# Softmax sums of an attention inverted by way of SyncE's DMAs instead of VectorE's transposes

**Profiler page.** One profiled execution on the slowest core, in us unless ns is written; L12 is line 12 of the kernel. 1 busy time (PEld: TensorE's weight loads), 2 busy tenths in 40 slices (PEclk: granted clock), 3 DMA queues, 4 the chain that ended last, 5 costly groups with the idle time before them and its releaser, 6 DMA issues.

```text
span 442.4 us, 7108 instructions
## 1 busy us (share of the span) xinstructions
PE 319.5 (72%) x2836; PEld 202.1 (46%) x2836; DVE 293.8 (66%) x529; ACT 179.6 (41%) x366; POOL 109.2 (25%) x158
## 2 busy tenths in 40 slices
PE   1676386990199726499946999899998999984470
PEld 0563353450046525346835655454554555543470
DVE  4684689999705386400051558888888898856677
ACT  2482347410336441000013245666666666562320
POOL 5761055995601010000000001111111111114013
PEclk9999998996599977589956579999999999998665
DMA  8600000002210000000000000000000000000000
GB/s 287 270 1 1 1 0 0 1 0 63 95 59 0 0 2 3 0 0 1 0 1 0 1 2 1 1 2 1 1 1 2 1 2 1 1 1 1 0 2 24
DMA packets 4901, 9.25 MB, mean 21 GB/s; under 512 B 2306, under 2 KB 2690, under 8 KB 4482
## 3 DMA queue, kind: packets, MB, share of 16 engines
q1 hardware_dynamic: 4868, 8.79, 5.5%
HBM read 8.51 MB, written 0.54 MB: 20 GB/s over the span
## 4 chain that ended last, share of the span: by engine, by line
PE 44%; DVE 43%; ACT 4%; issue 4%; POOL 3%; DMA 1%; SPq 0%; DVEq 0%; POOLq 0%; ACTq 0%
PE ps L1148 10%; PE ps L1122 7%; DVE negm L1586 7%; PE ps L1169 5%; PE ps L1154 3%; PE ps L1160 3%; DVE arena L1455 3%; DVE recipT L1602 2%; DVE arena L1456 2%; DVE arena L1458 2%; DVE sumsT L1596 2%; DVE arena L1435 2%; PE ps L1045 2%; DVE arena L1457 1%; DVE arena L1667 1%
## 5 line engine op out<-in xcount | busy, mean ns | idle before, releaser
L1586 DVE TENSOR_REDUCE negm<-ps 128x2 f32<-128x512 f32 x128 | 85.4, 679 | 29.2 <-PE ps L1148 28.3
L791 ACT ACTIVATE probT<-ps 128x512 f32<-128x512 f32 x128 | 69.5, 595 | 55.8 <-PE ps L1154 55.8
L1148 PE MATMUL ps<-wq,zr 32*128 32x256 f32 x512 | 87.5, 431 | 0.8 <-DVE negm L1586 0.8
L1154 PE MATMUL ps<-zmax,wq 32*128 32x256 f32 x512 | 79.2, 417 | 0.0
L1148 PEld LDWEIGHTS ps<-wq,zr 32*128 32x128 f32 x512 | 55.5, 198 | 28.5 <-DVE negm L1586 14.1
L594 POOL TENSOR_TENSOR o<-raw,recipT 128x256 f32<-128x256 f32 x32 | 23.6, 736 | 137.0 <-DVE recipT L1602 110.9
L1154 PEld LDWEIGHTS ps<-zmax,wq 32*128 32x128 f32 x512 | 49.5, 192 | 3.5 <-DVE zmax L1591 2.1
L1169 PE MATMUL ps<-probT,zp 128*32 128x256 f32 x512 | 41.0, 393 | 0.8 <-ACT raw L797 0.8
L1122 PE MATMUL ps<-u,arena 128*128 128x512 f32 (+42 forms) x128 | 31.3, 407 | 1.1 <-DVE u L1564 1.1
L1122 PEld LDWEIGHTS ps<-u,arena 128*128 128x128 f32 x128 | 21.5, 195 | 11.3 <-issue 6.3
L1567 DVE TENSOR_TENSOR sq<-ps,span 128x512 f32<-128x512 f32 x1 | 0.7, 692 | 32.9 <-PE ps L850 32.9
(11 more groups left out here) (324 smaller groups left out, 638.1 us busy)
## 6 DMA issues: line engine op xcount, KB each, us to landing
pack_p<-in_p SPq DMA_DIRECT2D x1, 1372.5 KB, 10.6
fwd<-in_fwd SPq DMA_DIRECT2D x1, 1024.0 KB, 8.5
inv<-in_inv SPq DMA_DIRECT2D x1, 1024.0 KB, 13.3
fwd<-mix_shifted SPq DMA_DIRECT2D x4, 256.0 KB
x<-mix_shifted SPq DMA_DIRECT2D x4, 256.0 KB
kq_fwd<-in_kq_fwd SPq DMA_DIRECT2D x1, 768.0 KB, 6.4
mphi<-in_mphi SPq DMA_DIRECT2D x1, 512.0 KB, 11.3
pack_c<-in_c SPq DMA_DIRECT2D x1, 351.5 KB, 4.5
```

The lines of the kernel that those rows point to most:

```text
L791: nc.scalar.activation(probT3[:, h % 8, :], ps[:, 3 + h % 3, :], ACT.Exp, scale=float(C) ** -0.5).then_inc(sem("exp3"), 1)
L1148: return mm(ps[:, h % 3, t * N:(t + 1) * N], zr[r, q // 4 * N + t * P:q // 4 * N + (t + 1) * P], wq[r, q % 8, :], start=True, stop=True, t ...
L1154: return mm(ps[:, 3 + h % 3, c * N:(c + 1) * N], wq[r, q % 8, c * P:(c + 1) * P], zmax3[r, q % 2, :], start=True, stop=True, tile_position ...
L1586: V.tensor_reduce(negm[:, h // 4 % 2, :, 32 * (h % 4)], ps[:, h % 3, :].rearrange("p (t n) -> p t n", t=2), AX_X, ALU.max, negate=True).th ...
```

**Starting point.**

| | before |
|---|---|
| time, median of 3 (us) | 443.83 |
| profiled execution: time, span (us) | 444.21, 442.4 |
| PE busy | 319.5 us, 72% |
| DVE busy | 293.8 us, 66% |
| ACT busy | 179.6 us, 41% |
| POOL busy | 109.2 us, 25% |
| attention's pipeline in the span | about 250 to 402 us |
| granted TensorE clock, 270 to 390 us | 1.00 |

**Computes.**

```python
# z: normalized tokens [256, 32]; per head h: Wq, Wk, Wv [32, 32], Wu [32, 32]
s = (z @ Wq[h]) @ (z @ Wk[h]).T / sqrt(32)        # [256, 256]
p = exp(s - s.max(axis=-1, keepdims=True))
o = (p @ z) / p.sum(axis=-1, keepdims=True)       # softmax, weights folded
y = sum over h of o @ (Wv[h] @ Wu[h]) + bu
x = x + y
```

**Patch.** For the first 28 of 32 quads, two quads together: SyncE copies the sums of the two quads (4 partitions x 512) to 64 partitions x 32 (`sums3`), DVE takes one reciprocal of 64 x 32, SyncE copies it back to 4 partitions x 512 (`inverse_rows`), and four further DMAs repeat each of these rows on 32 partitions (`recip_all`). The last four quads are inverted as before. ACT writes the weighed tokens straight into `o3` (12 buffers instead of 8; `raw3` is gone) and POOL scales them in place. The output rows of a batch are made eight slots later, those of the last two batches in slots 69 and 71.

```diff
-WEIGHED3, OUT3 = LAG + 2, LAG + 12
+WEIGHED3 = LAG + 2
+OUT_SLOTS = [8 * b + LAG + 20 for b in range(B - 2)] + [PAIRS + 5, PAIRS + 7]
+MOVED = QUADS3 - 4
...
+            for m in range(MOVED // 2):
+                half, row = slice(64 * (m % 2), 64 * (m % 2) + 64), o3[0:P:32, 2 * m % 12:2 * m % 12 + 2, :]
+                sp.wait_ge(sem("raw3"), 2 * m + 2)
+                sp.dma_start(sums3[half, :], row).then_inc(sem("sums_in"), 16)
+                sp.wait_ge(sem("inverse3"), m + 1)
+                if m >= 1:
+                    sp.wait_ge(sem("recip_all"), 64 * m)
+                sp.dma_start(inverse_rows[0:P:32, :], inverse3[half, :]).then_inc(sem("inverse_rows"), 16)
+                sp.wait_ge(sem("inverse_rows"), 16 * m + 16)
+                if m >= 2:
+                    sp.wait_ge(sem("o3"), 2 * m - 2)
+                for j in range(4):
+                    sp.dma_start(recip_all[32 * j:32 * j + 32, m % 2, :],
+                                 inverse_rows[32 * j:32 * j + 1, :].unsqueeze(1).to_broadcast([1, 32, 2 * N])).then_inc(sem("recip_all"), 16)
...
             for q in range(QUADS3):
                 pool.wait_ge(sem("raw3"), q + 1)
-                pool.wait_ge(sem("recipT"), q + 1)
-                if q >= 8 and q % 4 == 0:
-                    pool.wait_ge(sem("y3_ps"), q // 4 - 1)
-                tt(o3[:, q % 8, :], raw3[:, q % 4, :], recipT[:, q % 2, :], ALU.mult).then_inc(sem("o3"), 1)
+                if q < MOVED:
+                    pool.wait_ge(sem("recip_all"), 64 * (q // 2 + 1))
+                    inverse = recip_all[:, q // 2 % 2, q % 2 * N:(q % 2 + 1) * N]
+                else:
+                    pool.wait_ge(sem("recipT"), q - MOVED + 1)
+                    inverse = recipT[:, q % 2, :]
+                tt(o3[:, q % 12, :], o3[:, q % 12, :], inverse, ALU.mult).then_inc(sem("o3"), 1)
...
             def weighed_tokens(q):
                 act.wait_ge(sem("pv3_ps"), q + 1)
-                if q >= 4:
-                    act.wait_ge(sem("o3"), q - 3)
-                nc.scalar.copy(raw3[:, q % 4, :], ps[:, 7, 0:N]).then_inc(sem("raw3"), 1)
+                if q >= 12 and q % 4 == 0:
+                    act.wait_ge(sem("y3_ps"), q // 4 - 2)
+                nc.scalar.copy(o3[:, q % 12, :], ps[:, 7, 0:N]).then_inc(sem("raw3"), 1)
...
-                if k % 8 == OUT3 % 8 and OUT3 <= k:
+                if k in OUT_SLOTS:
                     pe.wait_ge(sem("zmax3"), min((k - 1) // 2, QUADS3))
-                    out_rows((k - OUT3) // 8)
+                    if k > PAIRS + 5:
+                        pe.wait_ge(sem("y3_ready"), B - 1)
+                    out_rows(OUT_SLOTS.index(k))
...
+            def invert_moved(m):
+
+                half = slice(64 * (m % 2), 64 * (m % 2) + 64)
+                dve.wait_ge(sem("sums_in"), 16 * m + 16)
+                if m >= 2:
+                    dve.wait_ge(sem("inverse_rows"), 16 * m - 16)
+                V.reciprocal(inverse3[half, :], sums3[half, :]).then_inc(sem("inverse3"), 1)
...
-                if k % 2 and 0 <= (k - WEIGHED3 - 2) // 2 < QUADS3:
+                if k % 2 and MOVED <= (k - WEIGHED3 - 2) // 2 < QUADS3:
                     invert_sums((k - WEIGHED3 - 2) // 2)
+                if k % 4 == (WEIGHED3 + 5) % 4 and 0 <= (k - WEIGHED3 - 5) // 4 < MOVED // 2:
+                    invert_moved((k - WEIGHED3 - 5) // 4)
```

More of the change, by code:

```diff
@@ L307, in build @@
         own3 = sb22("own3", P, 2, N)
-        o3 = sb("o3", P, 8, N)
-        raw3 = sb("raw3", P, 4, N)
+        o3 = sb("o3", P, 12, N)
         zp = sb("zp", P, 2 * B, C)
-        sb("kept", P, 10240 - (4872 + 2 * N + 12 * N + 2 * B * C))
+        recip_all = sb("recip_all", P, 2, 2 * N)
+        sums3, inverse3 = sb("sums3", P, C), sb("inverse3", P, C)
+        sb("kept", P, 10240 - (4872 + 2 * N + 12 * N + 2 * B * C + 4 * N + 2 * C))
         zs = sb22("zs", P, B * N)
@@ L321, in build @@
         negm = sb("negm", P, 2, 2, P)
+        inverse_rows = sb("inverse_rows", P, 2 * N)
         uv3 = sb("uv3", P, 4, C)
-        sb("kept_too", P, 2 * HEADS3 * P // 2 - 5 * P)
+        sb("kept_too", P, 2 * HEADS3 * P // 2 - 9 * P)
         x0, x1, x2, x3, x4, x5 = (sb(f"x{n}", P, PIX) for n in range(6))
@@ L819, in _ @@
                     keys(k // 8 + 1, k % 8 // 5)
-                if k % 8 == OUT3 % 8 and OUT3 <= k < PAIRS + LAG + 4:
-                    out_rows((k - OUT3) // 8)
+                if k in OUT_SLOTS[:-1]:
+                    out_rows(OUT_SLOTS.index(k))
             load_table(ACT.Sqrt)
@@ L1177, in out_rows @@
                 for g in range(4):
-                    ins = mm(ps[32 * g:32 * g + 32, 6, 0:N], uv3[:, g, :], o3[:, (4 * b + g) % 8, :],
+                    ins = mm(ps[32 * g:32 * g + 32, 6, 0:N], uv3[:, g, :], o3[:, (4 * b + g) % 12, :],
                              start=True, stop=True, tile_position=(0, 32 * g))
@@ L1191, in _ @@
             pe.wait_ge(sem("zeroed"), 4)
-            for k in range(PAIRS + OUT3 - 7):
+            for k in range(PAIRS + 8):
                 a, s = 2 * k, 2 * (k - LAG)
@@ L1229, in _ @@
                         pe.wait_ge(sem("keys_ready"), 2 * ((k - 2) // 8) + 3 + (k - 2) % 8 // 4)
-                    if (k - 1) % 8 == OUT3 % 8 and k > OUT3:
-                        pe.wait_ge(sem("y3_ready"), (k - 1 - OUT3) // 8 + 1)
+                    if k - 1 in OUT_SLOTS:
+                        pe.wait_ge(sem("y3_ready"), OUT_SLOTS.index(k - 1) + 1)
                     turn_max((k - 2) // 2)
@@ L1591, in tokens_and_max @@
                 V.tensor_tensor(zmax3[:, q % 2, :], ps[:, 6, 0:N], zr[:, q // 4 * N:(q // 4 + 1) * N], ALU.add).then_inc(sem("zmax3"), 1)
+            def invert_moved(m):
[4 more added lines that the diff above has]
+                V.reciprocal(inverse3[half, :], sums3[half, :]).then_inc(sem("inverse3"), 1)
             def invert_sums(q):
+                n = q - MOVED
                 dve.wait_ge(sem("raw3"), q + 1)
-                V.transpose(sumsT[:, :], raw3[:, q % 4, :]).then_inc(sem("sumsT"), 1)
-                dve.wait_ge(sem("sumsT"), q + 1)
+                V.transpose(sumsT[:, :], o3[:, q % 12, :]).then_inc(sem("sumsT"), 1)
+                dve.wait_ge(sem("sumsT"), n + 1)
                 V.reciprocal(recip3[:, :], sumsT[:, 0:N:32]).then_inc(sem("recip3"), 1)
-                dve.wait_ge(sem("recip3"), q + 1)
-                if q >= 2:
+                dve.wait_ge(sem("recip3"), n + 1)
+                if n >= 2:
                     dve.wait_ge(sem("o3"), q - 1)
```

**Outcome.** Run time went up by 8.5%.

| | before | changed kernel |
|---|---|---|
| time, median (us) | 443.54 (4 runs, 442.99 to 444.31) | 481.38 (4 runs, 479.89 to 483.06) |
| ratio to before, 95% interval | | 1.085 (1.080 to 1.090) |
| span of the profiled execution (us) | 442.4 | 480.9 |
| DVE busy | 293.8 us | 271.2 us |
| PE busy | 319.5 us | 339.0 us |

The kernel is 37.8 us slower. The change did take the transposes off DVE (22.6 us less busy), and it lost far more elsewhere.

What follows compares the result with a forecast made beforehand. The prediction took the alternation of DVE and PE in the last attention as the bound, with PE setting the pace after the change: 443.8 - 8.5 + 0.8 = 436.1 us, range 432.5 to 440.5.

Steps and rivals of the forecast that it cites:

- DVE's inversion is what PE waits for, and without it PE sets the pace: Last attention: inverting the softmax sums takes 1.08 us between two DVE maxima; PE waits 9.7 us in 23 waits.
- A gain of 8.5 us, PE's idle 1.3 us in each 20: Last attention: PE, busy 18.7 of 20 us, gains only its idle time, 8.5 us over some 130 us at full clock.
- the forecast 13.5: Last attention: DVE's busy time falls from 17.6 to about 13.5 us in each 20 once the inversion is moved.
- SyncE taken about 7 us of each 8.3 us round: SyncE's queue has room: transfers of the order of 2.4 us; about 12 us from sums to product, read 20 us later.
- The strongest other side, 446 us: Small scattered transfers take 4.5 us, SyncE's round 9.3 or more, DVE waits for sums, late tail; chance of slower 0.08.
- A charge of 0.8 us for less room at the end: Kernel's end: seventh batch's products ready late, four old-style ones queued behind on GpSimd, one more output stage; 0.8 us added.

**Why the prediction was wrong.**

The prediction was 436.1 us, a gain of 7.7; measured were 481.4, a loss of 37.8. The main cause: the four broadcasts of a round each read one row of one SBUF partition 32 times, and 256 KB read so took about 9.5 us, most of it at 27 to 35 GB/s with nearly all 16 DMA engines busy. The next sums, issued behind them, took 6 us to land, DVE waited in the middle of its work for the sums, and a round of two quads took 11.6 us (150.62 us in 13 rounds) instead of 9.2. With the same packets and bytes read from 32 partitions instead of one (31 of the 32 rows held ones, so the products are wrong and only the time counts), the kernel took 433.0 us. The source of the broadcasts is worth 48.4 us, more than the whole loss.

**DVE's inversion is what PE waits for, and without it PE sets the pace: right.** Where the DMAs were quick, PE's busy time in the attention was 20.00 of 20 us, as in this row of the kernel that reads from 32 partitions (the stretch and its length; busy us, with the number of instructions, of PE, its weight loads, DVE, ACT and POOL; then clock, DMA share, GB/s):

```profile
290.00:310.00 20.00, 20.00 (x255) 11.41 (x247) 14.63 (x27) 13.47 (x28) 4.42 (x6) 1.00 0.15 35
```

**A gain of 8.5 us, PE's idle 1.3 us in each 20: right in kind, a little small.** In that kernel it took 109.12 us from ACT's copy of quad 1 to that of quad 27 instead of 119.11, so 10.0 us less; its whole gain was 10.6 us, and 11.7 with the broadcasts cut to 4 KB each. DVE fell from 17.6 us in 20 to 14.6 to 16 and not to the forecast 13.5, because in a faster pipeline its remaining work is denser; it did not matter.

**SyncE taken about 7 us of each 8.3 us round: this step failed.** It counted three transfers a round (the sums, the reciprocals back, the broadcasts) and gave each the 2.4 us between the last DVE operation and the end of the span. That is 256 KB written from 128 partitions; a broadcast from one partition is another kind of transfer, and no row shown ahead of the prediction has one. Four such broadcasts of 64 KB took 9.5 us together, where the sum had 2.4 for them. They also took the DMA engines from the next copy of the sums, which landed after 5.9 to 7.3 us in place of 2.4; a small copy with no broadcast ahead of it took 1.8. With DVE's reciprocal and the copy back of 1.8 us, SyncE's round came to 11.6 us and not 7.

DVE works its list in order, so its wait for the sums (38.2 us in 13 rounds, 2.9 each) held up its next maxima, and PE waited for those: 25.5 us in 10 waits. The 2.9 us make up most of the 3.2 us by which a round was longer than the 8.4 with quick copies (109.12 us in 13 rounds). But SyncE's list also waits for the broadcasts before it copies back, and they landed within about 0.1 us of the sums in most rounds. Sums that came sooner would therefore not have made SyncE's own round short; which of the two waits set the pace was not separated.

The Trainium skill, "SBUF — State Buffer", section "Door 1: The DMA port swizzle", says that DMA bandwidth goes by the SBUF ports that the partitions reach, and lists 27.6 GB/s, measured with 1 MiB, for partitions 0 to 3, one port. The trace agrees with its 27 to 35 GB/s in most stretches; no run here tells a port from a partition. By that figure 256 KB take an estimated 9.5 us.

**The strongest other side, 446 us: the right mechanism, the wrong cause and size.** It had transfers of 4.5 us, SyncE's round at 9.3 and DVE waiting for the sums. The wait was there; but this account blamed small scattered transfers as such, and those were quick: the copy back of the same 8 KB took 1.79 us. With every broadcast cut from 64 to 4 KB and all transfers kept (most products then unnormalized), the kernel took 431.9 us.

**A charge of 0.8 us for less room at the end: too small, by the same cause.** The last broadcast landed 8.03 us after its issue, and the four quads inverted in the old way stood behind it on GpSimd. In the changed kernel (start us, us, what):

```profile
426.30 8.03 DMA recip_all<-inverse_rows
...
435.15 1.42 POOL o L615 x2
...
438.49 1.02 POOL o L615
```

The stretch from ACT's copy of quad 27 to the end of the last of these multiplications cost 6.5 us more than before. With copies from 32 partitions it cost nothing (16.8 us, 17.1 before).

**The rest of the change costs nothing: right.** The sum had no term for it. With all quads inverted by DVE as before, but the 12 buffers, the product in place and the late output rows kept, the kernel took 443.8 us, ratio 1.000.

The granted clock is an effect, not the cause. After a wait PE came back at the lower of its two levels, 1.2 GHz: the stretch from 342 to 349 us of the changed kernel shows 0.50 to 0.57 where the kernel before had 1.00. But a round took 11.2 us (from ACT's copy at 273.1 us to the one at 284.3) at a granted clock of 1.00 too. And SyncE issued the next sums within 0.05 us of its last broadcast in most rounds, so there the loop of DMAs, and not PE, set the pace.

**What to carry to other kernels.**

The bytes of a DMA do not give its price alone; where they are read from can be worth more, as 64 KB show here that landed in 2.0 or in 5.8 us. Before work is moved to a broadcast from one partition, time one such transfer, and count it against the DMAs issued after it, also on another queue. A transfer whose result is needed late still costs whoever needs the DMA engines next. And a wait for a DMA in the middle of an in-order engine's list needs slack for the time that the DMA takes when the DMA engines are loaded (6.3 us here, against 1.8 when they are free), or else must stand later in the list.

**What was not expected of the hardware.**

- 16 DMA engines reading 2 KB rows of one partition moved 27 to 35 GB/s together in most stretches of 1 us; the same packets from 32 partitions reached 117 GB/s in a stretch of 1 us, and a 64 KB copy landed in 2.0 us instead of 5.8. Whether what counts is the one partition, its port, or the repeated reading of one row was not separated, and neither was the one stretch in a round at 70 GB/s explained.
- Slow broadcasts also held up the issuing engine: SyncE's issue of the sums took a median of 2.16 us behind them, and 0.60 behind the quick copies.
- 8 KB in rows of 128 B, the scattered kind, took 1.79 us, a little less than the 2.0 us of the 256 KB store at the kernel's end.
